# Rotary steps of the next head pair spread over 25 of 40 slots, key and query stacks sent in halves, no steps for a ninth pair

**Profiler page.** One profiled execution on the slowest core, in us unless ns is written; L12 is line 12 of the kernel. 1 busy time (PEld: TensorE's weight loads), 2 busy tenths in 40 slices (PEclk: granted clock), 3 DMA queues, 4 the chain that ended last, 5 costly groups with the idle time before them and its releaser, 6 DMA issues.

```text
span 862.2 us, 24496 instructions
## 1 busy us (share of the span) xinstructions
PE 779.8 (90%) x9964; PEld 511.4 (59%) x9964; DVE 670.0 (78%) x1609; ACT 485.6 (56%) x849; POOL 664.3 (77%) x716
## 2 busy tenths in 40 slices
PE   2746899999999999999999999999999999999768
PEld 1323466666676666666675667666665666676335
DVE  6875588778877888788878887888788877775674
ACT  7530365655655556556655665566656655666543
POOL 1753499978998898889987998799979997898100
PEclk9975699999999999999999999999999999999978
DMA  9340002030113012210212030303030303000223
GB/s 263 85 110 0 2 2 61 16 76 2 38 40 75 2 26 51 51 26 17 61 26 50 3 75 2 75 2 75 2 75 2 75 3 75 2 3 2 50 63 84
DMA packets 19712, 37.70 MB, mean 44 GB/s; under 512 B 5520, under 2 KB 10768, under 8 KB 19600
## 3 DMA queue, kind: packets, MB, share of 16 engines
q1 hardware_dynamic: 19600, 36.13, 17.6%
HBM read 6.69 MB, written 1.05 MB: 9 GB/s over the span
## 4 chain that ended last, share of the span: by engine, by line
PE 70%; DVE 23%; issue 3%; ACT 3%; POOL 1%; DMA 0%; DVEq 0%; ACTq 0%
PE WK L557 11%; PE ST L582 10%; PE ST L581 10%; PE OO L601 6%; PE OO L603 6%; PE OO L599 6%; DVE MP L1009 5%; DVE WK L1005 4%; DVE WK L1050 3%; DVE XN L1053 2%; PE WK L611 2%; PE WK L545 2%; DVE ON L1028 2%; PE WK L546 1%; PE WK L547 1%
## 5 line engine op out<-in xcount | busy, mean ns | idle before, releaser
L1432 POOL TENSOR_TENSOR PL<-PR 128x512 f16<-128x512 f32 (+3 forms) x640 | 564.5, 913 | 103.4 <-ACT PR L1275 102.0
L1275 ACT ACTIVATE PR<-ST,SC 128x512 f32<-128x512 f32 (+3 forms) x640 | 375.0, 620 | 237.5 <-PE ST L582 135.5
L1009 DVE TENSOR_REDUCE MP<-WK 128x1 f32<-128x512 f32 x384 | 259.8, 686 | 82.4 <-PE WK L557 79.7
L599 PE MATMUL OO<-LS,PR 128*128 128x65 f16 x2176 | 230.9, 192 | 0.9 <-POOL PL L1432 0.7
L557 PE MATMUL WK<-KK,QS 128*128 128x512 f16 (+3 forms) x640 | 225.6, 355 | 6.3 <-DVE XN L1053 3.6
L601 PE MATMUL OO<-LS,PR 128*128 128x64 f16 x2176 | 230.3, 193 | 0.0
L603 PE MATMUL OO<-LS,PL 128*128 128x65 f16 x2176 | 229.8, 192 | 0.0
L582 PE MATMUL ST<-QM,KL 65*128 65x512 f16 (+3 forms) x640 | 224.7, 351 | 0.0
L581 PE MATMUL ST<-QS,KK 128*128 128x512 f16 (+3 forms) x640 | 223.4, 349 | 0.0
L599 PEld LDWEIGHTS OO<-LS,PR 128*128 128x128 bf16 x2176 | 201.7, 97 | 28.6 <-POOL PL L1432 1.4
L601 PEld LDWEIGHTS OO<-LS,PR 128*128 128x128 bf16 x2176 | 200.1, 97 | 23.2 <-issue 0.3
(11 more groups left out here) (234 smaller groups left out, 832.1 us busy)
## 6 DMA issues: line engine op xcount, KB each, us to landing
QS<-SG SPq DMA_DIRECT2D x64, 128.0 KB, 2.3
KK<-SG SPq DMA_DIRECT2D x60, 128.0 KB, 2.3
QM<-SG SPq DMA_DIRECT2D x32, 128.0 KB, 2.4
KL<-SG SPq DMA_DIRECT2D x32, 128.0 KB, 2.4
SG<-COS SPq DMA_DIRECT2D x16, 128.0 KB, 2.3
X<-x SPq DMA_DIRECT2D x4, 256.0 KB, 4.1
COS<-cosT SPq DMA_DIRECT2D x2, 512.0 KB, 10.4
SIN<-sinT SPq DMA_DIRECT2D x2, 512.0 KB, 13.1
```

What stands on the lines that cost most here:

```text
L599: pe.matmul(o, PH[:, b, j, ts], LS[:, k0 + j, 0:L + 1], start=(k0 + j + t == 0), stop=False, skip_group_check=True)
L1009: v.tensor_reduce(best, WK[:, bank_of(n), 0:w], AX.X, ALU.max).then_inc(piece_done, 1)
L1275: act.activation(PR[:, g % PBUF, j, n0:CH], ST[:, scores_bank(g - LAG, j), n0:CH], ACT.Exp, scale=SC[:, 0:1]).then_inc(probs_ready, 1)
L1432: pool.tensor_tensor(PL[:, b, j, n0:CH], PR[:, b, j, n0:CH], PH[:, b, j, n0:CH], ALU.subtract)\
```

**Timings so far.**

- time, median of 3 runs: 862.4 us (858.72 to 864.14)
- the profiled execution's own time: 864.03 us
- its span in the profile: 862.2 us
- mean granted TensorE clock: 0.964 of full
- PE / PEld busy: 779.8 us (90%) / 511.4 us (59%)
- DVE busy: 670.0 us (78%)
- POOL busy: 664.3 us (77%)
- ACT busy: 485.6 us (56%)
- chain that ended last: PE 70%, DVE 23%, issue 3%, ACT 3%, POOL 1%

**Task.**

```python
q = jnp.einsum('bsd,qd->bsq', x, wq).reshape(B, S, H, D).transpose(0, 2, 1, 3)
kv_latent = jnp.einsum('bsd,ld->bsl', x, w_kv_down)
k = jnp.einsum('bsl,ql->bsq', kv_latent, w_k_up).reshape(B, S, H, D).transpose(0, 2, 1, 3)
v = jnp.einsum('bsl,ql->bsq', kv_latent, w_v_up).reshape(B, S, H, D).transpose(0, 2, 1, 3)
q = q * cos + _rotate_half(q) * sin
k = k * cos + _rotate_half(k) * sin
scores = jnp.einsum('bhsd,bhtd->bhst', q, k) / jnp.sqrt(jnp.float32(D))
scores = scores + causal[None, None]
probs = jax.nn.softmax(scores.astype(jnp.float32), axis=-1).astype(q.dtype)
out = jnp.einsum('bhst,bhtd->bhsd', probs, v)
out = out.transpose(0, 2, 1, 3).reshape(B, S, H * D)
return jnp.einsum('bsq,dq->bsd', out, wo)
```

**Modification.** The program becomes one list of 320 slots and 4 more. The steps of the next pair go to slots 0, 3, 7, 10, 14, 17, 21 and 24 instead of 0, 2, 5, 7, 10, 12, 15 and 17, and in the order: queries of the first 1024 tokens, keys of the same, queries and keys of the other 1024. Each stack is copied in two halves of 1024 tokens with semaphores of their own, and what reads it waits for its half. No step is made for a ninth pair; the zeroed columns for it go. The banks of scores and works rotate by three without a break at the start of a body, where before the first three works waited for all maxima and rows before them.

```diff
-START = 5
-ROPE_SLOTS = tuple(5 * k // 2 for k in range(ROPES))
+TOTAL = PAIRS * SLOTS
+ROPE_SLOTS = tuple(7 * k // 2 for k in range(ROPES))
+ROPE_PARTS = ((0, 0), (0, 1), (1, 0), (1, 1), (0, 2), (0, 3), (1, 2), (1, 3))
+HALF_STACKED, HALF_STACKED_LOW = 128, 64
...
 def rope_of_slot(w, lag):
 
     ahead, at = divmod(w - lag, SLOTS)
-    return (ROPE_SLOTS.index(at), ahead + 1) if w >= lag and at in ROPE_SLOTS else None
+    if w < lag or at not in ROPE_SLOTS or ahead + 1 >= PAIRS:
+        return None
+    return ROPE_SLOTS.index(at), ahead + 1
...
-        def scores_bank(w, j):
-
-            return (2 * (w % SLOTS) + j - 2 * START) % (2 * SLOTS) % 3
+        def scores_bank(g, j):
+
+            return (2 * g + j) % 3
...
-                at = (2 * (g - LAG - START) + j) % (2 * SLOTS)
-                back = 3 if at >= 3 else at - max(b for b in range(-3, 0) if (b + 2 * SLOTS) % 3 == n)
-                if not isinstance(units, int) or 2 * g + j >= back:
-                    pe.wait_ge(probs_ready, 2 * (units + g) + j + 1 - back)
+                if 2 * g + j >= 3:
+                    pe.wait_ge(probs_ready, 2 * g + j - 2)
...
-                    if len(used) < WORK_BANKS:
-
-                        was = [use for use in in_order(BODY) if bank_of(use[3]) == bank_of(n)][-1]
-                        pe.wait_ge(*bank_read(*was[:3], i, back=1))
-                        pe.wait_ge(piece_done, i * (2 * MAXES) + PIECES_BEFORE)
-                        pe.wait_ge(mt_copied, i * (2 * NCH) + ROWS_BEFORE)
-                    else:
-                        was, b, f = used[-WORK_BANKS][:3]
-                        pe.wait_ge(*((rope_product, b + 1) if f is None else bank_read(was, b, f, i)))
...
+                if n >= WORK_BANKS:
+                    pe.wait_ge(*bank_read(*ALL_WORKS[n - WORK_BANKS][:3]))
...
+            def stack(pair_, slot, half):
+
+
+                cs, n = slice(half * 2 * CH, (half + 1) * 2 * CH), pair_ * ROPES + (half + 1) * NCH
+                sp.wait_ge(high_ready, n)
                 if pair_:
-                    sp.wait_ge(scores_ready, 2 * (i * SLOTS + (slot + 1) * UNITS))
+                    sp.wait_ge(scores_ready, 2 * ((pair_ - 1) * SLOTS + (slot + 1) * UNITS))
                 for at, of in STACKS[slot]:
...
+                    sp.dma_start(QS[at:at + HD // 2, slot, cs], SG[of:of + HD // 2, 0, cs]).then_inc(stacked[slot][half], 16)
+                    for low in range(2):
+                        sp.dma_start(KK[HD * low + at:HD * low + at + HD // 2, slot, cs], SG[of:of + HD // 2, 2, cs])\
+                            .then_inc(stacked[slot][half], 16)
+                sp.wait_ge(low_ready, n)
...
+            for i in range(PAIRS):
+                more = i + 1 < PAIRS
+                mrow(2 * i, 3)
+                mrow(2 * i + 1, 0)
+                mrow(2 * i + 1, 1)
                 if more:
-                    stack_q(0, i, 1)
-                mrow(i, 1, 2)
+                    stack(i + 1, 0, 0)
+                mrow(2 * i + 1, 2)
+                mrow(2 * i + 1, 3)
                 if more:
-                    stack_k(0, i, 1)
...
+                    stack(i + 1, 0, 1)
+                    mrow(2 * i + 2, 0)
+                    mrow(2 * i + 2, 1)
+                    stack(i + 1, 1, 0)
+                    mrow(2 * i + 2, 2)
+                    stack(i + 1, 1, 1)
```

More of the change, by code:

```diff
@@ L66 @@
 SLOTS = 2 * UNITS
-FIRST_TRANSPOSES = SLOTS - 1 + TURN_LAG
-START = 5
-ROPE_SLOTS = tuple(5 * k // 2 for k in range(ROPES))
+TOTAL = PAIRS * SLOTS
+FIRST_TRANSPOSES = TOTAL - 1 + TURN_LAG
+ROPE_SLOTS = tuple(7 * k // 2 for k in range(ROPES))
+ROPE_PARTS = ((0, 0), (0, 1), (1, 0), (1, 1), (0, 2), (0, 3), (1, 2), (1, 3))
+HALF_STACKED, HALF_STACKED_LOW = 128, 64
 CHUNK_MAXED = {max(p for p, (t, _, _) in enumerate(PIECES) if t // 4 == c): c for c in range(NCH)}
+CHUNK_PIECE = {min(p for p, (t, _, _) in enumerate(PIECES) if t // 4 == c): c for c in range(NCH)}
@@ L88, in works_of_slot, with pieces_of_slot @@
+def pieces_of_slot(w):
+    return [divmod((w + AHEAD) * PER_SLOT + j, MAXES) for j in range(PER_SLOT) if (w + AHEAD) * PER_SLOT < H * MAXES]
+def works_of_slot(w):
+    first, second = [], []
+    for e, p in pieces_of_slot(w - 1):
         if p in CHUNK_MAXED:
             first.append(("mrow", CHUNK_MAXED[p], e))
-    for (e, p), place in zip(pieces(w), (first, second)):
+    for (e, p), place in zip(pieces_of_slot(w), (first, second)):
         place.append(("max", p, e))
     for swapped in range(2):
-        if more and rope_of_slot(w, swapped):
-            k, pairs = rope_of_slot(w, swapped)
-            second.append(("rope", 2 * k + swapped, 2 * pairs))
+        if rope_of_slot(w, swapped):
+            k, pair = rope_of_slot(w, swapped)
+            second.append(("rope", 2 * k + swapped, 2 * pair))
@@ L96, in works_of_slot @@
     for lag, kind in ((TURN_LAG, "turn"), (OUT_LAG, "out")):
         e, u = divmod(w - lag, UNITS)
-        if e >= 0 and e % 2 and (e < 2 or more) and u in CHUNK_END:
+        if 0 <= e < H and e % 2 and u in CHUNK_END:
             first.append((kind, CHUNK_END[u], e))
[L100 to L112, removed]
@@ L115, in in_order @@
-def in_order(uses):
-    return [use for w in uses for place in uses[w] for use in place]
+    return first, second
 PROLOGUE = [("rope", r) for r in range(2 * ROPES)]
@@ L122 @@
     PROLOGUE += [("max", _p)] + ([("mrow", CHUNK_MAXED[_p])] if _p in CHUNK_MAXED else [])
[L124 to L129, removed]
+WORKS, _n = [], len(PROLOGUE)
+for _w in range(TOTAL + OUT_LAG):
+    WORKS.append([])
+    for _place in works_of_slot(_w):
+        WORKS[_w].append([(*use, _n + j) for j, use in enumerate(_place)])
+        _n += len(_place)
+ALL_WORKS = [(kind, a, 0, n) for n, (kind, a) in enumerate(PROLOGUE)]
+ALL_WORKS += [use for places in WORKS for place in places for use in place]
 FFN_AFTER = (16, 17, 18, 20)
@@ L166, in build @@
         SIN = sb("SIN", [P, S])
[L168 to L171, removed]
+        WQH = sb("WQH", [P, WCOLS], F16)
+        WQL = sb("WQL", [P, WCOLS], F16)
+        WKH = sb("WKH", [P, WCOLS], F16)
+        WKL = sb("WKL", [P, WCOLS], F16)
         GGH = sb("GGH", [P, PAIRS * D], F16)
@@ L241, in build @@
         FFN_BANKS = (OU, RS, OU, RS)
-        TURN_BANK, OUT_BANK = (n % WORK_BANKS for *_, n in in_order(LAST)[-2:])
+        TURN_BANK, OUT_BANK = (n % WORK_BANKS for *_, n in ALL_WORKS[-2:])
         SPARE_BANK = WORK_BANKS - TURN_BANK - OUT_BANK
@@ L281, in build @@
         first_stack, second_half = sem("first_stack"), sem("second_half")
-        stacked = [sem("slot0_stacked"), sem("slot1_stacked")]
-        stacked_low = [sem("slot0_low_stacked"), sem("slot1_low_stacked")]
+        first_low = sem("first_low_stacked")
+        stacked = [[sem(f"slot{slot}_half{half}_stacked") for half in range(2)] for slot in range(2)]
+        stacked_low = [[sem(f"slot{slot}_half{half}_low_stacked") for half in range(2)] for slot in range(2)]
         piece_done, best_ready = sem("piece_done"), sem("best_ready")
@@ L310, in bank_of, with chunk, bank_read @@
             return n % WORK_BANKS
-        def scores_bank(w, j):
-            return (2 * (w % SLOTS) + j - 2 * START) % (2 * SLOTS) % 3
-        def bank_read(kind, a, e, i, back=0):
+        def scores_bank(g, j):
+            return (2 * g + j) % 3
+        def chunk(e, c):
+            return e * NCH + c
+        def bank_read(kind, a, e):
             if kind == "rope":
-                return rope_product, i * (2 * ROPES) + ((e // 2 - back) * (2 * ROPES) + a + 1)
+                return rope_product, e // 2 * (2 * ROPES) + a + 1
             if kind == "max":
-                return piece_done, i * (2 * MAXES) + ((e - 2 * back) * MAXES + a + 1)
+                return piece_done, e * MAXES + a + 1
             if kind == "mrow":
-                return mt_copied, i * (2 * NCH) + ((e - 2 * back) * NCH + a + 1)
-            chunks = (e // 2 - back) * NCH + a + 1
-            return (turn_low, i * NCH + chunks) if kind == "turn" else (acc_ready, i * NCH + (chunks + NCH))
+                return mt_copied, chunk(e, a) + 1
+            return (turn_low, chunk(e // 2, a) + 1) if kind == "turn" else (acc_ready, NCH + chunk(e // 2, a) + 1)
         @block.sync
@@ L367, in stack_k @@
-                    sp.dma_start(QM[at:at + HD // 2, slot, :], SG[of:of + HD // 2, 0, :]).then_inc(stacked_low[slot], 16)
-                sp.wait_ge(low_ready, i * (2 * NCH) + (n + 2 * NCH))
+                    sp.dma_start(QS[HD + at:HD + at + HD // 2, slot, cs], SG[of:of + HD // 2, 1, cs])\
+                        .then_inc(stacked[slot][half], 16)
                 for at, of in STACKS[slot]:
-                    sp.dma_start(KL[at:at + HD // 2, slot, :], SG[of:of + HD // 2, 3, :]).then_inc(stacked_low[slot], 16)
@@ L372, in mrow @@
-            def mrow(i, e, c):
-                sp.wait_ge(mt_copied, i * (2 * NCH) + e * NCH + c + 1)
```

(271 more changed lines are left out.)

95 lines of the change are left out of this document (32 added, 63 removed).

**Predicted.** TensorE was taken to set the pace, with GpSimd and VectorE a second limit where rotary steps are packed. From 862.4 us, 3 us for the ninth pair and 8.4 us over 7 periods gave 851 us, range 839 to 861.

**Effect.** New time over old: 1.0106, so slower.

The changed kernel takes 871.19 us (869.15 to 871.58), the kernel before 862.12 us beside it: a ratio of 1.0106, 95% interval 1.0071 to 1.0140. It is slower by 9 us. Its profiled execution took 870.93 us.

What follows compares the result with a forecast made beforehand.

Steps and rivals of the forecast that it cites:

- The ninth pair: Two rotary steps of an unneeded pair removed: 2.6 us on TensorE, 4.2 us on VectorE, counted as 3 us saved.
- The waits at a body's start and the score banks: At each pair's slot 5, waits for earlier maxima and two-bank rotation go; with the spreading 1.2 us a period, 8.4 us.
- The spreading itself: Rotary steps over more slots give back only TensorE's idle time, 2.6 us a period; 1.2 us expected with the removed waits.
- Stacks in halves: Half stacks still land slots before their reader, so they cost nothing.
- The way to the other side: Late rotary steps meet turns and output products, second half stack leaves late: 2 us a period, 873 us; slower 0.04.

**Why the prediction was wrong.**

The forecast was 851 us, 11 us faster; measured were 871.19 us, 9 us slower.

**Main cause.** The rotary steps sit on the slots 0, 3, 7, ... 24 with no regard to where TensorE waits for VectorE, and TensorE works in the order of its program: at such a wait it stands, though matmuls that could run stand behind the waiting one. At the rows of maxima of slots 13 and 27 it stands until VectorE has reduced the last maxima. In slot 25 the new place puts two VectorE operations (0.69 us each) ahead of that reduction; at slot 12 it takes away the rotary product that TensorE used to do while it would have waited. TensorE's waits for rows of maxima rose from 1.3 to 3.0 us a pair (by 0.64 us at slot 13, 0.79 at slot 27, and 0.26 at slot 7), and the period from 89.59 to 91.31 us, in about seven periods 12 us. With the old slots alone put back the kernel took 859.02 us, 0.9988 of the kernel before, with the new ones 1.0106; with the new slots kept and only the rows' transposes moved behind three matmuls of their slot it took 842.24 us, 0.9796.

**The ninth pair: right as far as it shows.** The prediction took 3 us for two steps gone. The last stretch of the trace is 3.0 us shorter (126.6 against 129.6 us); with the two steps put back the ratio rose by 0.34%, 2.9 us, within overlapping intervals. With the old slots and the two steps gone that stretch was only 1.8 us shorter than before, so the 3 us are no more exact than 2 to 4.

**The waits at a body's start and the score banks: wrong.** The prediction gave their removal and the spreading together 1.2 us a period. With the old slots and everything else changed the period was 89.86 us against 89.59 before: nothing came back. The waits were in the code, but no row put a length on them. In the pair of the trace before, TensorE has no stop in slots 5 and 6, where they stand; the nearest is one of 0.20 us in slot 7, and for the bank of a rotary step, which the changed kernel waits for too (0.41 us with the old slots put back).

**The spreading itself: the step that failed.** The prediction argued that GpSimd had no idle time in the stretch with the steps and that TensorE idled 2.6 us a period, which spreading could give back in part; it cost 1.72 us a period instead. It bounded the gain by a sum of idle time and never asked for which wait that idle time stood: half of it, 1.3 us a pair, was for rows of maxima behind VectorE, and whether a step makes such a wait longer or fills it depends on the slot. Steps over slots 0 to 21 with the one of slot 10 at slot 12 gave a period of 89.54 us, and with that one at slot 10, 90.68 us. GpSimd did not set the period either: its work per pair stayed at 79.2 to 79.4 us while the period went from 88.03 to 91.31 us.

**Stacks in halves: right that they cost nothing large.** With them and the old slots the kernel takes what the one before took, and no wait of TensorE for a copy shows in the pair looked at; what is left open is 0.27 us a period.

**The way to the other side.** It was put as late steps colliding with turns and output products, or the second half stack leaving after the last row of maxima: 2 us a period, 873 us. The size was near by luck: one of the two places was near (slots 24 and 25), but the collision is with the rows of maxima, there and at slot 13, and what stops TensorE is VectorE's reduction. The output product's wait of 0.8 us after the change replaces a rotary product's of 0.7 us before and adds next to nothing. So the 4% given to a slower kernel were too little for a way whose size could be written down.

**What to carry to other kernels.**

When side work is moved about in a software pipeline, list the waits of the engine that sets the pace and the slot of each, and count for each what the move puts on the releasing engine ahead of it and what it takes from the waiting engine there. Work of the pacing engine just ahead of a wait of its own is free up to the length of that wait, and work of the releasing engine there costs its full length less that: here 1.23 us of VectorE against 0.43 us of TensorE made a stop 0.79 us longer. Where such a wait stands first in its slot, moving it behind work that is ready can be worth more than placing the side work well: here it took the ratio to the kernel before from 1.0106 to 0.9796, some 27 us.

**What the runs showed of the hardware.**

Half the size hardly made a DMA shorter: the stacks' copies from SG took 2.3 to 2.4 us from issue to landing at 128 KB and 2.0 us at 64 KB (median of each group; the first line is of the kernel before, the others of the one after), and twice as many of them cost at most the 0.27 us a period that is open.

```profile
KK<-SG SPq DMA_DIRECT2D x60, 128.0 KB, 2.3
...
KK<-SG SPq DMA_DIRECT2D x128, 64.0 KB, 2.0
QS<-SG SPq DMA_DIRECT2D x120, 64.0 KB, 2.0
```

The Trainium skill, SBUF — State Buffer, in "The DMA setup-cost knee", states a nearly fixed cost of about 2 us for every transfer; these landings agree with a large fixed part.
